# Attention of a four-layer block: prologue, mask and row maxima rebuilt, and the next layer's weights transposed in its tail

## What was changed

- Start: the first halves of Wq and Wk are loaded ahead of the second halves, the two biases go through ScalarE's DMA queue, and TensorE does 12 transposes into an unused bank before its first projection. The second Q and K projections and the V projection move into the first steps and write banks that the pipeline does not need yet. The low part of the decay table is subtracted once on GpSimd and its shifted copies are made by ScalarE.
- Mask: one fp32r matmul for each bank (5 in a unit) adds the causal triangle, through an operand that repeats it; before, 8 bf16 matmuls did so.
- Maxima: they are turned into two rows alone, and ScalarE copies two rows into QT; the two matmuls that rebuilt the whole of QT in PSUM for each unit are gone.
- The nine groups of feed-forward weight transposes, and ScalarE's copies of them, move from `fp4_ffn` into attention's last steps, into one buffer `fw` that first holds attention's projection inputs. Some of attention's exponent tiles lie in the buffers of layer 3's weights, which `fp4_ffn` loads later.
- The LayerNorm takes its statistics by two tiles, and the clearing of semaphores with its barrier between the two functions is left out; the meeting of the engines at the end of the function's block stays.

```diff
--- before.py
+++ after.py
+        first = DC * W * 3
+        qk = fw[:, 0:2 * DC * W].rearrange("p (i c n) -> p i c n", i=2, c=DC)
+        xT = fw[:, 2 * DC * W:first].rearrange("p (c n) -> p c n", c=DC)
+        wq, wk = (fw[:, first + i * DC * D:first + (i + 1) * DC * D].rearrange("p (c n) -> p c n", c=DC) for i in range(2))
+        bv_row = fw[:, first + 2 * DC * D:first + 2 * DC * D + D]
...
+        PT_first = [K["wh"][:, :, :, :].rearrange("p c e n -> p (c e) n"), K["wout"][:, :, :].rearrange("p (i h) n -> p i (h n)", h=2)]
+        PT_first += [sb(f"PT{i}", [P, BANKS - 1, W])[:, :, :] for i in (2, 3)]
+
+        def PT(r, i):
+            return PT_first[r][:, i, :] if i < BANKS - 1 else PT_last[:, r, :]
...
-                sp.dma_start(wq[:, :, :], Wq.rearrange("(c p) n -> p c n", p=P)).then_inc(wq_in, 16)
-                sp.dma_start(wk[:, :, :], Wk.rearrange("(c p) n -> p c n", p=P)).then_inc(wk_in, 16)
-                for dst, src in ((bqc, bq), (bkc, bk)):
-                    sp.dma_start(dst[:, :], src.rearrange("(c p) -> p c", p=P), allow_slow_non_contiguous=True).then_inc(b_in, 16)
+                for n, sides in enumerate((((wq, Wq, wq_in), (wk, Wk, wk_in)), ((wq, Wq, late_in), (wk, Wk, late_in)))):
+                    for dst, src, done in sides:
+                        sp.dma_start(dst[:, :, n * P:(n + 1) * P], src.rearrange("(c p) n -> p c n", p=P)[:, :, n * P:(n + 1) * P]).then_inc(done, 16)
...
-                for n, (i, at, w) in enumerate(DECAY_PARTS):
-                    pool.wait_ge(ld_done, n + 1)
-                    nc.gpsimd.tensor_tensor(ld_lo[:, i, at:at + w], ld[:, 0:w], ld_hi[:, i, at:at + w].bitcast(F32), ALU.subtract).then_inc(lo_done, 1)
+                pool.wait_ge(ld_done, 1)
+                nc.gpsimd.tensor_tensor(ld_lo[:, 0, :], ld[:, :], ld_hi[:, 0, :].bitcast(F32), ALU.subtract).then_inc(lo_done, 1)
...
+                for h in range(2):
+                    pair = slice(2 * h, 2 * h + 2)
+                    pool.wait_ge(mv_done, 2 * h + 2)
+                    nc.gpsimd.tensor_scalar(rstd[:, pair], mv[:, pair, 1], EPS_LN, 1.0, ALU.add, ALU.mult).then_inc(eps_done, 1)
+                    pool.wait_ge(eps_done, h + 1)
+                    nc.gpsimd.tensor_tensor(rstd[:, pair], rstd[:, pair], mhalf[:, pair], ALU.pow).then_inc(rstd_done, 1)
...
+                def weights_out(i):
+                    act.wait_ge(wt_mm, i + 1)
+                    for dst, rows, at in groups[i][1]:
+                        done = nc.scalar.copy(dst, w_banks[i][0:rows, at])
+                    done.then_inc(wt_out, 1)
...
-                            nc.scalar.copy(QT[s + 1][:, :], psM[0][:, :]).then_inc(misc_free[0], 1)
+                            nc.scalar.copy(QT[s + 1][MAXROW:MAXROW + 2, :], psM[0][0:2, :]).then_inc(misc_free[0], 1)
...
+                for i in range(3, len(groups)):
+                    weights_out(i)
...
+                    dve.wait_ge(y_done, h + 1)
+                    for t in (2 * h, 2 * h + 1):
+                        nc.vector.bn_stats(stats[:, t, :], y[:, t, :]).then_inc(st_done, 1)
+                    for t in (2 * h, 2 * h + 1):
+                        dve.wait_ge(st_done, t + 1)
+                        nc.vector.bn_aggr(mv[:, t, :], stats[:, t, :]).then_inc(mv_done, 1)
                 for t in range(TPS):
-                    dve.wait_ge(y_done, t // 2 + 1)
-                    nc.vector.bn_stats(stats[:, t, :], y[:, t, :]).then_inc(st_done, 1)
-                for t in range(TPS):
-                    dve.wait_ge(st_done, t + 1)
-                    nc.vector.bn_aggr(mv[:, t, :], stats[:, t, :]).then_inc(mv_done, 1)
-                dve.wait_ge(rstd_done, 1)
-                for t in range(TPS):
+                    dve.wait_ge(rstd_done, t // 2 + 1)
...
-                        nc.tensor.matmul(psN[b % RN][:, c:c + n], QT[u][:, k * P:(k + 1) * P], KZ[u % RKZ][:, a, 0:n], start=True, stop=False)
-                        last = nc.tensor.matmul(psN[b % RN][:, c + k * P:c + n], identb[:, :], maskb[:, :], start=False, stop=True)
-                    last.then_inc(sn_mm, 1)
+                        nc.tensor.matmul(psN[b % RN][:, c:c + n], QT[u][:, k * P:(k + 1) * P], KZ[u % RKZ][:, a, 0:n], start=c == 0,
+                                         stop=False)
+                    places = [c // P + k for a, k, c in BY_QUERY[i]]
+                    count, stride = len(places), places[-1] - places[0] if len(places) > 1 else 1
+                    diagonals = psN[b % RN][:, :].rearrange("p (b n) -> p b n", n=P)[:, places[0]:places[-1] + 1:stride, :]
+                    nc.tensor.matmul(diagonals, ident_r[:, :], maskr[:, :].unsqueeze(1).broadcast_to([P, count, P]), start=False,
+                                     stop=True).then_inc(sn_mm, 1)
...
+                pe.wait_ge(id_done, 1)
+                for i in range(WARM):
+                    nc.tensor.transpose(psO[:, i % TPS * P:(i % TPS + 1) * P], ident[:, :], ident[:, :])
                 pe.wait_ge(xt_in, 16)
                 pe.wait_ge(wq_in, 16)
-                project(0, wq, 0)
+                project(psM[0], wq, 0).then_inc(misc_mm[0], 1)
                 pe.wait_ge(wk_in, 16)
-                project(1, wk, 0)
+                project(psM[1], wk, 0).then_inc(misc_mm[1], 1)
+                pe.wait_ge(late_in, 2 * 16)
+                project(late_qk[0], wq, 1).then_inc(late_mm, 1)
...
+                    free(0, "max", u)
                     pe.wait_ge(max_done, (u + 1) * BANKS)
                     for t in range(TPS):
-                        last = nc.tensor.matmul(psM[0][:, t * P:(t + 1) * P], nm[u % 2][:, t, :], ident_r[:, :], start=False, stop=t == TPS - 1)
+                        last = nc.tensor.matmul(psM[0][0:2, t * P:(t + 1) * P], nm[u % 2][:, t, :], ident_r[:, :], start=True, stop=True)
...
+                def turn_weights(i):
+
+                    if i % 3 == 0:
+                        pe.wait_ge(w_done, i + 3)
+                    if i == 0:
+                        pe.wait_ge(max_done, UNITS * BANKS)
+                    if i == 2:
+                        pe.wait_ge(exp_done, UNITS * BANKS)
+                    if i in BANK_BEFORE:
+                        pe.wait_ge(wt_out, BANK_BEFORE[i] + 1)
+                    for src, rows, at in groups[i][0]:
+                        n = src.shape[0]
+                        done = nc.tensor.transpose(w_banks[i][0:rows, at:at + n], src, ident[0:n, 0:n])
+                    done.then_inc(wt_mm, 1)

                 for s in range(FIRST, LAST):
+                    if s == UNITS:
+                        turn_weights(0)
...
-                                project(0, wq, 1)
-                                project(1, wk, 1)
-                            if s == VALUES:
+                            if s == FIRST:
+                                project(late_qk[1], wk, 1).then_inc(late_mm, 1)
                                 pe.wait_ge(v_in, 2 * 16)
                                 project_values(0)
+                            if s == REST:
                                 project_values(1)
                             if s >= 6 and s % 4 == 2:
                                 heads_across((s - 6) // 4)
-                        if i == BANKS - 2 and has(s + 1):
-                            free(0, "max", s + 1)
-                            pair_rows(0, s + 1, False)
...
+                    if s == UNITS:
+                        turn_weights(1)
                     if has(s - 2) and s % 2 == 1:
                         sums_across((s - 3) // 2)
+                    if s == UNITS + 1:
+                        turn_weights(2)
+                        turn_weights(3)
+                turn_weights(4)
                 pe.wait_ge(o_in, 2 * 16)
                 pe.wait_ge(misc_free[1], use(1, "heads", 1) + 1)
                 for h in range(2):
@@ -630,6 +717,8 @@
                         for c in range(DC):
                             last = nc.tensor.matmul(psM[h][:, i * D:(i + 1) * D], OT[:, c, t * P:(t + 1) * P], wo[:, c, :], start=c == 0, stop=c == DC - 1)
                     last.then_inc(misc_mm[h], 1)
+                for i in range(5, len(groups)):
+                    turn_weights(i)
...
-                sp.wait_ge(wt_mm, len(groups))
...
-                for i in range(EARLY):
-                    weights(i)
...
+        fw = turned.enter_context(nc.sbuf_tensor("fw", [P, 2 * DC * I + -(-I // P) * D], F32))
         if "A" in stages:
-            attention(nc, sems, a["L0_attn_x"], a["xT"], X, C, prep, [a[f"L0_ffn_{n}"] for n in ("w_gate", "w_up", "w_down")],
+            attention(nc, sems, a["L0_attn_x"], a["xT"], X, C, prep, K, fw, [a[f"L0_ffn_{n}"] for n in ("w_gate", "w_up", "w_down")],
                       *(a[f"L0_attn_{n}"] for n in ("Wq", "bq", "Wk", "bk", "Wv", "bv", "Wo", "bo")))
-            end_stage(nc, sems)
```

(64 more changed lines are left out.)

189 lines of the change are left out of this document (75 added, 114 removed).

## The program it belongs to

```python
# layer 1: 16 heads of 16 columns, causal softmax with a power-law decay
Q, K, V = (proj(Wq, bq), proj(Wk, bk), proj(Wv, bv))
scores = einsum('bhnd,bhmd->bhnm', Q, K) / sqrt(dk) + power_law_mask(N, 0.25)   # j > i: -inf
out = einsum('bhnm,bhmd->bhnd', softmax(scores), V)
x = layernorm(x + out @ Wo + bo)
# layer 2: every operand rounded to FP4 in blocks of 16 along its last dimension
h = silu(fp4_linear(x, w_gate)) * fp4_linear(x, w_up)       # 256 -> 704
x = layernorm(x + fp4_linear(h, w_down))                    # 704 -> 256
# layer 3: gated delta rule with a convolution; layer 4: ternary feed-forward (both as before)
```

## Where the time went without the edit

| what | value |
|---|---|
| time, median of 3 runs | 485.54 us (478.05 to 488.02) |
| profiled execution: its own time, its span | 482.55 us, 480.4 us |
| granted TensorE clock, mean of the profiled core | 0.873 |
| busy, of the span: PE, DVE, ACT, POOL | 86%, 70%, 44%, 28% |
| 0 to 10 us: PE busy, DVE busy | 1.90 us, 7.80 us |
| 10 to 20 us: PE busy, granted clock | 6.24 us, 0.95 |
| 20 to 25 us: PE busy, granted clock | 4.85 us, 0.50 |
| 60 to 80 us: PE, DVE, ACT busy | 20.00 us, 14.19 us, 12.38 us |
| 110 to 115, 115 to 120 us: PE busy | 3.30 us, 0.04 us |
| 120 to 125, 125 to 130 us: granted clock | 0.50, 0.50 |
| 130 to 140, 140 to 150 us: PE, DVE busy | 9.14 and 7.72 us, 9.33 and 9.45 us |

### One profiled run, no edit

The page is one execution under the profiler, slowest core; times in us unless marked ns, Lnnn a source line. Parts: engine busy times, 40 slices in busy tenths (PEclk is TensorE's granted clock), DMA queues, the critical chain, the costliest instruction groups (busy, mean ns, idle before and its releaser), DMA issues. The chain is left out here.

```text
span 480.4 us, 10712 instructions; the slowest of 8 cores (469.1 to 480.4 us)
## 1 busy us (share of the span) xinstructions
PE 415.5 (86%) x4168; PEld 334.1 (70%) x4168; DVE 335.0 (70%) x812; ACT 211.9 (44%) x503; POOL 132.8 (28%) x215
## 2 busy tenths in 40 slices
PE   3689999983989876889999999999999999986791
PEld 1347777752656655668999799877997798865371
DVE  7467967963979344777568887799779984463455
ACT  2444655640523112633265546554665433243350
POOL 4501131142000122351433263455434202012001
PEclk9799999999598865677578888999999999999896
DMA  6700000000571000040011000200000000000001
GB/s 150 226 1 1 1 1 1 1 1 0 115 217 39 0 0 2 3 112 3 3 36 76 1 3 9 105 1 3 5 1 1 2 5 1 1 1 0 0 2 44
DMA packets 17041, 14.12 MB, mean 29 GB/s; under 512 B 9264, under 2 KB 15200, under 8 KB 16992
## 3 DMA queue, kind: packets, MB, share of 16 engines
q1 hardware_dynamic: 16992, 13.45, 10.2%
HBM read 12.91 MB, written 0.54 MB: 28 GB/s over the span
## 5 line engine op out<-in xcount | busy, mean ns | idle before, releaser
L1768 DVE SCALAR_TENSOR_TENSOR gd_YK<-gd_bk,dc_cw,gd_YK 128x511 f32<-128x511 f32 (+2 forms) x48 | 35.3, 745 | 1.2 <-ACT gd_YK L1590 0.4
L329 ACT ACTIVATE at_PT<-at_psT 128x512 f32<-128x512 f32 x40 | 24.0, 599 | 21.4 <-PE at_psT L536 21.0
L451 DVE TENSOR_REDUCE at_nm<-at_psN 128x1 fp32r<-128x512 f32 (+2 forms) x48 | 23.0, 509 | 12.8 <-PE at_psN L520 12.4
L1685 ACT COPY gd_O<-gd_bk 64x128 f32<-64x128 f32 x56 | 13.6, 259 | 32.2 <-PE gd_bk L2241 32.0
L1702 ACT COPY gd_ZS<-gd_bk 128x128 f32<-128x128 f32 x40 | 10.7, 268 | 38.5 <-PE gd_bk L2281 38.5
L2281 PE MATMUL gd_bk<-gd_L,gd_NTb 64*64 64x32 f32 x640 | 25.2, 233 | 0.9 <-DVE gd_L L1823 0.9
L1093 POOL TENSOR_TENSOR dc_wlo<-dc_wh,dc_whi 128x512 fp32r<-128x512 f32 x14 | 18.3, 1326 | 26.5 <-ACT dc_whi L1090 25.1
L2310 PE MATMUL gd_bk<-gd_U,gd_ZS 64*64 64x32 f32 x640 | 25.4, 235 | 0.0
L2281 PEld LDWEIGHTS gd_bk<-gd_L,gd_NTb 64*64 64x64 f32 x640 | 23.3, 152 | 3.0 <-issue 1.8
L519 PE MATMUL at_psN<-at_KZ,at_QT 128*128 128x128 f32 (+2 forms) x64 | 21.7, 398 | 4.2 <-DVE at_nm L451 2.5
L1975 DVE SCALAR_TENSOR_TENSOR gd_V<-gd_bk,gd_cneg,gd_VV 64x128 f32<-64x128 f32 x56 | 17.2, 348 | 11.3 <-PE gd_bk L2241 10.8
(11 more groups left out here) (413 smaller groups left out, 1195.5 us busy)
## 6 DMA issues: line engine op xcount, KB each, us to landing
dc_wh<-in_L_attn_W_qkvz SPq DMA_DIRECT2D x4, 1024.0 KB, 7.3
dc_wout<-in_L_attn_W_out SPq DMA_DIRECT2D x1, 1024.0 KB, 12.9
prep<-in_L_ffn_w_fc SPq DMA_DIRECT2D x1, 1024.0 KB, 8.5
prep<-in_L_ffn_w_proj SPq DMA_DIRECT2D x1, 1024.0 KB, 9.7
gd_gb<-gates SPq DMA_DIRECT2D x12, 64.0 KB, 4.2
prep<-in_L_ffn_w_down SPq DMA_DIRECT2D x1, 704.0 KB, 10.8
prep<-in_L_ffn_w_gate SPq DMA_DIRECT2D x1, 640.0 KB, 9.7
prep<-in_L_ffn_w_up SPq DMA_DIRECT2D x1, 640.0 KB, 9.4
```

The costliest lines, as they stand in the source:

```text
L329: nc.scalar.activation(PT[s % RPT][:, i, :], psT[n % RT][:, :], ACT.Exp).then_inc(exp_done, 1)
L451: done = nc.vector.tensor_reduce(out[:, k, col:col + 1], ps[:, c:c + (k + 1) * P], AX.X, ALU.max)
L1768: nc.vector.scalar_tensor_tensor(out[:, s:W], bank_[:, 0:W - s], cw[:, j, head(f, e), CONVK - 1 - s:CONVK - s], out[:, s:W], ALU.mult, ALU ...
```

## On the chip

Faster: a run takes 3.5% less time than it did.

| | kernel before | changed kernel |
|---|---|---|
| time, median | 481.80 us of 4 runs (477.09 to 488.02) | 462.27 us of 4 runs (461.18 to 463.39) |
| ratio to the kernel before | 1 | 0.9647 (95% interval 0.959 to 0.9703) |
| profiled execution: its own time, its span | 482.55 us, 480.4 us | 462.69 us, 460.6 us |

The ratio is taken over undisturbed runs alone, and on the 478 to 480 us that these give for the kernel before it is 17 us. Where the 17 us lie is best read core by core, because the cores differ by more than some of the effects. The table holds medians over the cores of the two profiled executions. Cores 4 and 5 of the execution before are left out of it: from 141 to 301 us their granted clock reached 0.81 at most, where the others reached 1.00. "The copy of the turned heads" is ScalarE's last copy before the output projection.

The account below looks back on a forecast made before the run. It took start waits, TensorE in attention's main loop, and VectorE from LayerNorm to the first hidden tile as setting the pace. Gains of 7 + 5 + 3.3 = 15.3 us gave about 470 us, range 462 to 479 us.

Parts of the forecast that it names:

- 7 us from TensorE's main loop: Attention's main loop: two dropped matmuls (0.46 us) and cheaper masks save about 0.95 us in each of 8 units, 7 us.
- 5 us at the start: Start: 3.5 us from second projections and half of V moved into waits, 1.5 us from warm-up and smaller loads.
- The part of it put down to the warm-up and the smaller loads: Start, ahead of and in the first projections: warm-up transposes and smaller loads save 1.5 us.
- 3.5 us for moved work: Start: second projections and half of V fit into waits up to 19 us, out of the pipeline, saving 3.5 us.
- 3.3 us at the hand-over and in the feed-forward: LayerNorm to feed-forward: 2.3 us net at the hand-over, and perhaps 1 us more later in the feed-forward.
- LayerNorm: Hand-over: taking the LayerNorm's statistics by two tiles saves about 1.3 us.
- meeting: Between attention and feed-forward: leaving out the semaphore clearing saves 0.7 us.
- tail: Attention's tail: the 36 moved transposes fit in its gaps but for about 0.7 us, a cost.
- later feed-forward: Feed-forward, later part: perhaps 1 us more gained.
- The first microsecond named: Feed-forward's start: without transposes ahead of the first gate product, VectorE waits another 1 us less.
- The strongest way to be no faster: Feed-forward starts on idle TensorE, clock lost longer; VectorE or mask weight loads eat loop gain: near 482 us; slower 0.03.

## Looking back

### Why the prediction was right, and where its steps missed

Forecast were 470 us, 462 to 479 us, and faster; measured were 462.27 us, at the very edge of the range, a ratio of 0.9647 (0.959 to 0.9703). The sum of the gains was 15.3 us, and 17 us were measured. The 470 us come from 485.54 us, the median of the three runs known then; from 479 us, the value that belongs to the ratio, the same sum gives 464 us. The total agreed better than its terms: part of that is luck, as the loop gave 3 us less than forecast and two unchanged layers gave 3.9 us that nobody had counted.

**The main cause.** The largest part that could be shown by taking it back out is the place of the 36 weight transposes. With them back in the feed-forward alone the kernel took 473.86 us (ratio 0.9876): 11 of the 17 us were gone. It is not that the feed-forward is rid of them: with the transposes in both places the ratio was 0.9639, the same as without. What counts is that they stand in the attention's tail. With them TensorE was busy for 3.88 of the 4 us that end 1.4 us ahead of the output projection, and the projection's 16 matmuls took 3.69 us on all 64 cores of the eight kernels profiled with them. Without them it was busy for 2.56 us in the same window, and on 10 of 24 cores the granted clock fell to 0.50, the level of 1.2 GHz, around the start of the projection, which then took 5.1 to 6.74 us. "TensorE: Matmul & The Clock Gate" of the Trainium skill (section "What's actually happening") says that the throttled state is the default and activity lifts it; the trace agrees in so far as the clock fell there only with the emptier tail. The activity ahead was the same on the other 14 cores, which kept the clock, so what decides between cores is open.

Among these 14 are all eight of the kernel before: the slow projection is a risk of a tail without transposes and not a term of the table's 17 us. Of the 11 us the projection explains 1.4 us as a median and 3.0 us on the worst cores, the rest of the feed-forward 2.3 us, and layers 3 and 4, at a lower clock, 5.3 us, less 0.4 us in the tail; about 2 us more lie in the start and the main loop, which the move leaves alone and whose medians differ as much between kernels with the same code there.

The rest of the 17 us, by the traces: 5.3 us at the start, 4.1 us in the loop, and 2.6 us from the LayerNorm by two tiles and the missing barrier. The parts overlap, since the kernel before did not pay for the slow projection that the kernel with the transposes moved back pays for. Of these three only the last was taken back out as a whole, and the kernel then took 467.95 us, 4 us more by ratio.

**What stays open.** Layers 3 and 4, unchanged, took 294.3 us before and 290.4 us after; 295.7 us with the transposes put back in the feed-forward alone, and 288.6 us with them in both places. The granted clock in the first 60 us of layer 3 had a median of 0.67 before and 0.74 after. One kernel's median says little: with the transposes in the tail, medians from 286.5 to 292.4 us came out of eight kernels with almost the same code. The pattern over cores says more: of 21 cores without transposes in the tail (three more, held at a lower clock for a time, are left out), 11 took 295.6 to 296.1 us; of the 64 with them none took more than 294.3 us. Why the tail of the first layer should tell there, 60 us later, is not known. It is not by way of the projection: with the transposes put back, one core had its projection at 3.69 us and still took 295.7 us. A delay of 1.3 to 1.4 us on VectorE, put ahead of its first work on x or ahead of layer 3, left the median at 290.3 and 290.4 us. The total swings by these 4 to 7 us, and a forecast from the touched code can't have them.

**"7 us from TensorE's main loop": right that the loop gets shorter, wrong in size and in what was named.** The loop went from 74.0 to 69.9 us. With the eight old masks and the two 512-column matmuls put back it took 70.5 us, and kernels that share the new loop lie at 69.9 to 71.1 us, so nothing of the 7 us can be told from the scatter. The step failed where it took TensorE's unbroken busy time as proof that nothing else was close, and read VectorE's room from its busy share, 14.2 of 20 us.

A chain was close, and busy shares don't show chains: VectorE scales a piece of weights, GpSimd multiplies it twice (1.06 us each), and VectorE's next operation on it took 0.87 us beside GpSimd, 0.42 us alone. Before, this chain already set two of the steps between one turning of the maxima and the next, at 8.3 us with TensorE idle for 0.24 to 0.27 us on core 5, and TensorE the four after them. The change took work from TensorE in all of them. A step without a product with V still lasted 8.29 us, with TensorE now idle for 0.44 us; with TensorE's old work back it lasted 8.09 us, without idle time, and with GpSimd's second multiply cut down 7.83 us. The two steps with a product with V did get shorter, from 10.05 to 9.54 us each, and were 9.86 us with the old work back.

The rest of the 4.1 us is in the first two steps: on core 5 the first fell from 13.50 to 8.65 us, as it lost the V projection and VectorE's splitting of the second Q and K projections, and 3.2 us of it were given back in the next. On four of the table's six cores before, the first took 15.0 us, as the clock fell to 0.50 within it. In the kernel before, a cut of GpSimd's second multiply to one block left the total as it was (ratio 0.9994), though the loop got 1 us shorter; the profiled execution had a slow output projection on five of eight cores.

"SBUF — State Buffer" of the Trainium skill (section "SBUF: two separate sides") says that VectorE, in some kinds of operation, and GpSimd share a port pair as an exclusive lock, which the one that starts first holds for its whole instruction; the trace agrees that VectorE waits: the operation that started at 64.23 us inside GpSimd's (63.76 to 64.82 us) ended at 65.10 us, 0.28 us behind GpSimd's end. A lock that held it back for the whole of GpSimd's operation would put it 0.42 us behind; the measurement decides, and it was held back for a little less.

**"5 us at the start": right in size, 5.3 us, in part by other means.** The part of it put down to the warm-up and the smaller loads was mis-sized: without the warm-up the first scores by key start at 26.25 us, as with it, and Wq arrived no more than half a microsecond sooner. The scores by query start 0.8 us sooner; most of the gain lies behind them, up to the first scores by key, where 11.75 us became 7.52 us. The second Q and K projections (4.0 us from start to start on core 5) left this stretch, half of the V projection (1.5 us) came into it, and its granted clock rose from a median of 0.76 to 1.00. An estimate from these rows: 11.75 us of nearly unbroken TensorE work at 0.76 would be about 9 us at 1.00, so the clock accounts for some 3 us and the moved work for the rest. The forecast held the low clock within its 3.5 us for moved work, and no run separates the two.

**"3.3 us at the hand-over and in the feed-forward": right in kind, 4.3 us measured.** LayerNorm 1.5 us (forecast 1.3), meeting 1.1 us (0.7), tail -0.4 us (-0.7), later feed-forward 2.1 us (1). The first microsecond named, VectorE's wait at its first hidden tile, came to nothing as a median: 12.3 us before and after, because most cores did not wait there; the slowest core had been read for all.

**The strongest way to be no faster, a longer loss of TensorE's clock:** it named the right quantity with the wrong sign. The changed kernel keeps the clock in the attention's tail, and had more of it in layer 3.

### What to carry to other kernels

Small work that another engine will need later is best put into a sparse stretch of TensorE ahead of a dependent matmul chain: it cost 0.4 us there and can keep the clock up for the chain. Before counting a gain from a shorter TensorE step, follow VectorE and GpSimd round one whole step, as two limits can lie close together and neither busy share tells. And when a change moves the time by more than its stretches do, compare the unchanged stages core by core before explaining the rest, and take the scatter of a stage from kernels that share its code.

### What the runs showed of the hardware

- The same output projection took 3.69, 5.1 to 5.2 or 6.74 us on different cores of one execution, by the granted clock alone, after the same 2.56 of 4 us of TensorE's work on each.
- Unchanged layers of some 290 us took from 283.6 to 296.1 us, by core and kernel; values near 285, 289, 293 and 296 us came back in several kernels.
- Twelve transposes that ended at 4.3 us let projections from 6.2 to 6.6 us on go at 0.45 us a pass on three of eight cores, and at 0.90 us on two whose data came in the same interval.
- One 128x512 VectorE operation with a scalar went from 0.42 to 0.87 us beside a GpSimd multiply; shortening TensorE's work ahead of it made the overlap longer, and the step stayed at 8.29 us.
